# Attention recurrence: new sections of the value sums, new place of the fold, another GpSimd share, dots ordered by step residue

## The chip, the cores and the metric

The kernel runs on 1 core of one Trainium2 chip. The metric is the device time of one execution, in microseconds (us). Before the change the median of 3 runs is 4234.2 us (4232.59 to 4241.68).

## The reference, cut to what matters

An audio tower layer on `x` (64 sequences, 125 positions, 128 channels, fp32): a gated linear recurrence, an attention with fast weights, and a small fp8 feed-forward. The change touches the second half of the attention, a recurrence over the 64 entries of the first axis. For each of 126 positions ("bsz") and 8 heads it is:

```python
def rec_step(carry, inp):
    R, h = carry
    zt, kt, vt, bt = inp
    qh = jax.nn.softmax(h, axis=-1)
    v_old = jnp.einsum('bhij,bhj->bhi', R, kt)
    R = R + (bt * (vt - v_old))[..., :, None] * kt[..., None, :]
    h = zt + jnp.einsum('bhij,bhj->bhi', R, qh)
    return ((R, h), h)
_, hs = jax.lax.scan(rec_step, (R0, h0), (z, rk, rv, rbeta))
```

The kernel has rewritten it: the corrected values y(s) of all 64 steps are computed beforehand, without h. What is left is h(t) = z(t) + sum over s <= t of y(s) * (k(s) . softmax(h(t-1))). So step t needs t+1 dot products with the keys so far (the history) and a sum of t+1 value vectors weighted by them, and it needs h(t-1) first.

## The kernel before, in words

Three stages follow one another: the gated recurrence and the attention's setup (which writes keys, values y and z to scratch in HBM), `recurrence` (lines 1037 to 1361), and `finish`. The change lies wholly in `recurrence`.

It makes 2 passes (`Fori(0, NPASS)`), each over 64 of the 128 padded positions. In a pass the 64 positions times 8 heads are split into two groups g = 0, 1 of four heads (half a partition index and two heads each). The groups have no dependency on each other; a *slot* is one (step t, group g), and the slots (0,0), (0,1), (1,0), ... follow one another in each engine's written order: 128 slots a pass, 256 in all. Every engine has its own instruction stream, and the order in it is written out by hand; engines meet only at semaphores. A slot of step t has n = t+1 history entries in p = ceil(n/4) *pieces* of four entries, so 8 slots a pass have the same p (4 steps, 2 groups).

What a slot (t, g) does:

- ACT (`exponentials`, L1236): the exponentials of h(t-1) and their sum, for each of two heads. Needs the row maxima `nm` (DVE, L1272), which the *fold* of (t-1, g) is followed by.
- PE `turn` (L1164): transposes the exponentials; ACT copies them into place (L1244, `qstat`).
- PE `cross` (L1180): 16 matmuls (32 records) of 8n columns, in two halves xh, into `xdots`: dot products of all pairs of four positions.
- DVE mask (L1318, one per half): multiplies by `own`, which keeps only each position's own.
- PE `gather` (L1189): picks the dots out of the masked rows and puts history entry 4m+s4 on partitions 32*s4 and up, column m, of `dots`.
- ACT (L1248): if the slot has pieces for GpSimd, it copies the dots to SBUF (`coef`), since GpSimd works from there. The DVE waits for this copy too before its own products of such a slot.
- Products: for each piece one `tensor_tensor` of 128x512 elements, on DVE (L1290) or GpSimd (L1358), as `plan` says.
- PE `mix` (L1204): 4 matmuls (8 records) per piece add the product into `hsum`. They wait for the piece.
- DVE `fold` (L1303, two instructions): h(t) = hsum / den + z(t), then the maxima (L1272).

The pieces of a slot are cut into four sections A1, A2, B1, B2 (`cut`, L1059). PE's written order in slot k is: cross(k), mix B1 of slot k-1, gather(k), mix B2 of k-1, mix A1 of k, turn(k+1), mix A2 of k. DVE's is: reciprocal, two masks of k, its products of B2 of k-1, its products of A1 of k, fold of k-1 (or fold before A1, if B2 is empty), its products of A2 and B1 of k. So turn(k+1), which needs the exponentials that follow the fold of k-1, stands behind the sum A1 in PE's queue, and cross(k+1) behind A2.

SP stores h after each step and loads z four steps ahead (L1148, L1131). At the start of a pass it issues the loads of the keys and of the values y (32 issues of L1141); the DVE waits for the first of them, and at t = 16 for the rest.

Of the kernel before, what the change touches and what calls it, by code (L numbers as in the profile page):

```python
# [26 lines left out]
N = 64  # L27
# [1009 lines left out]
def recurrence(nc, k_scr, y_scr, z_scr, ident):  # L1037
# [33 lines left out]
    DVES, POOLS = before(N, "dve"), before(N, "pool")  # L1071
    COEFS = sum("pool" in p for p in plans)

    with ExitStack() as c:
# [81 lines left out]
        def _(pe):  # L1156
            pe.wait_ge(s_mask, 6)
            pe.wait_ge(s_set, 3 + 2 * SLOTS)
            with pe.Fori(0, NPASS) as p:
# [10 lines left out]
                def cross(t, g):  # L1170
                    n = t + 1
                    if t == 0:
                        pe.wait_ge(s_k, p * 64 + 64)
                    pe.wait_ge(s_qs[g], p * (2 * N) + 2 * t + 2)
                    for xh in range(2):
                        for odd in range(2):
                            for xt in range(4):
                                x = xh * 8 + xt * 2 + odd
                                at = 32 * x if odd else 32 * x + 16
                                ins = pe.matmul(xb[g][xh][32 * xt:32 * xt + 32, 0:8 * n], qs[g][:, at:at + 32],  # L1180
                                                ks[:, :, x, 2 * g:2 * g + 2, 0:n], start=not odd, stop=bool(odd))
                        ins.then_inc(s_x[g], 1)

                def gather(t, g):
                    n = t + 1
                    for xh in range(2):
                        pe.wait_ge(s_xm[g], p * (2 * N) + 2 * t + xh + 1)
                        for s4 in range(min(4, n)):
                            ins = pe.matmul(dots_of(g)[32 * s4:32 * s4 + 32, :, :, 0:-(-(n - s4) // 4)],  # L1189
                                            pick[:, 0:32] if xh else pick[:, 16:48],  # L1190
                                            xm[g][xh][:, 0:8 * n].rearrange("p (j s) -> p j s", j=8)[:, :, s4::4],
                                            start=not xh, stop=bool(xh))
                    ins.then_inc(s_d[g], 1)
# [59 lines left out]
        def _(dve):  # L1253
# [11 lines left out]
            for g in groups:  # L1265
                dve.memset(dq[g][:, 0:8 * NM], 0.0).then_inc(s_mask, 1)
            dve.wait_ge(s_mask, 6)
            dve.wait_ge(s_set, 3 + 2 * SLOTS)
            with dve.Fori(0, NPASS) as p:
# [4 lines left out]

                def multiply(t, g, part):
                    order = plans[t]
                    for m in sections[t][part]:
                        if order[m] != "dve":
# [33 lines left out]
                for k, (t, g) in enumerate(slots):  # L1312
                    n = t + 1
                    dve.wait_ge(s_exp[g], p * (2 * N) + 2 * t + 2)
                    dve.reciprocal(rden[g][:, :], den[g][:, :]).then_inc(s_rden[g], 1)
                    for xh in range(2):
                        dve.wait_ge(s_x[g], p * (2 * N) + 2 * t + xh + 1)
                        dve.tensor_tensor(xm[g][xh][:, 0:8 * n].rearrange("p (j s) -> p j s", j=8),  # L1318
                                          xb[g][xh][:, 0:8 * n].rearrange("p (j s) -> p j s", j=8),
                                          own[:, :, None].broadcast_to([128, 8, n]), ALU.mult).then_inc(s_xm[g], 1)  # L1320
                    if k:
                        multiply(*slots[k - 1], B2)
                        late = len(sections[slots[k - 1][0]][B2]) > 0
# [338 lines left out]
```

## Time and profile before

| | us |
|---|---|
| median of 3 runs | 4234.2 |
| the profiled execution | 4234.69 |
| its span, first to last instruction | 4232.9 |
| mean granted TensorE clock | 0.834 of 2.4 GHz |
| busy: PE / DVE / GpSimd / ACT | 2983.3 / 3012.2 / 2089.8 / 1357.1 |
| DVE busy in 1900 to 2955 us (the first pass) | 630.36 |

Times of an instruction are those of its engine; a row of the timeline merges neighbours of one kind ("x6") and gives the start, then the duration of all of them. A row of windows gives the length of a stretch, then for each engine the busy time and the number of instructions, then the granted TensorE clock. The stretches used below begin and end where SP stores h after a step, so one of them holds 4 steps (8 slots) of one p.

### The profile page before, as it was taken

The numbers are of one execution on the slowest core, as the hardware profiler recorded it, in microseconds if no ns is written. First come the engines' busy times: TensorE is split into PE (matmuls) and PEld (weight loads), VectorE is DVE, ScalarE is ACT, GpSimd is POOL, SyncE is SP. The second block draws the span as 40 slices with busy tenths as digits, with TensorE's granted clock in tenths as the row PEclk, the third lists the DMA queues.
The fourth block names the chain that finished last, engine by engine and source line by source line (L and its number), as shares of the span: only waits on it lengthen the run. The fifth ranks groups of instructions, "written<-read, shape, count | busy, mean of one in ns | idle before, by whom it ended". The sixth has DMA issues, their size and how long they took to land. (4 is left out here: it accounts for less than half of the span.)

```text
span 4232.9 us, 149307 instructions
## 1 busy us (share of the span) xinstructions
PE 2983.3 (70%) x58961; PEld 1976.1 (47%) x58961; DVE 3012.2 (71%) x7524; ACT 1357.1 (32%) x3765; POOL 2089.8 (49%) x3245
## 2 busy tenths in 40 slices
PE   3326777777777777764777788888467778888782
PEld 1114555556665565652444444444244444444381
DVE  6988888988888898863445566777344556777665
ACT  2224444444454454432222222111222222211141
POOL 4546666766676676650122345555012234555504
PEclk7667888888888888875578999999568899999995
DMA  1000111111111111127000000000600000000151
GB/s 37 15 6 19 39 40 38 35 38 38 38 43 36 35 38 38 40 53 173 24 18 18 17 20 18 15 18 26 167 24 20 17 19 18 17 15 18 38 168 39
DMA packets 130412, 162.13 MB, mean 38 GB/s; under 512 B 17536, under 2 KB 94032, under 8 KB 128688
## 3 DMA queue, kind: packets, MB, share of 16 engines
q1 hardware_dynamic: 129712, 152.41, 13.4%
q8 instruction: 486, 7.96, 0.8%
q14 instruction: 214, 1.75, 0.1%
HBM read 76.92 MB, written 75.43 MB: 36 GB/s over the span
## 5 line engine op out<-in xcount | busy, mean ns | idle before, releaser
L1358 POOL TENSOR_TENSOR yprod<-ys,coef 128x512 f32<-128x512 f32 (+3 forms) x784 | 806.5, 1060 | 1290.0 <-ACT coef L1248 1290.0
L1204 PE MATMUL hsum<-yprod,fold 128*32 128x128 f32 x17408 | 801.6, 294 | 197.5 <-DVE yprod L1290 189.9
L1290 DVE TENSOR_TENSOR yprod<-ys,dots 128x512 f32<-128x512 f32 (+3 forms) x1392 | 871.7, 677 | 37.2 <-DMA ys<-y_scr 24.1
L1318 DVE TENSOR_TENSOR xmask<-xdots,own 128x8 f32<-128x8 f32 (+56 forms) x512 | 219.6, 429 | 758.8 <-PE xdots L1180 757.5
L1204 PEld LDWEIGHTS hsum<-yprod,fold 128*32 128x32 f32 x17408 | 436.6, 114 | 508.4 <-DVE yprod L1290 410.9
L1180 PE MATMUL xdots<-ks,qstat 128*32 128x8 f32 (+31 forms) x8192 | 596.4, 444 | 98.1 <-ACT qstat L1244 58.6
L1003 POOL TENSOR_TENSOR xi<-xi,prod 128x112 f32<-128x112 f32 (+29 forms) x992 | 400.0, 403 | 77.7
L1180 PEld LDWEIGHTS xdots<-ks,qstat 128*32 128x32 f32 x8192 | 260.0, 133 | 368.4 <-issue 161.8
L575 PE MATMUL bank<-rhs,xexp 64*64 64x64 f32 x8192 | 333.6, 251 | 137.3 <-POOL xexp L1010 80.0
L999 POOL TENSOR_TENSOR prod<-lt,xi 128x112 f32<-128x112 f32 (+29 forms) x992 | 360.7, 364 | 83.4 <-DVE lt L878 8.4
L575 PEld LDWEIGHTS bank<-rhs,xexp 64*64 64x64 f32 x8192 | 320.1, 165 | 155.7 <-issue 155.4
L1236 ACT ACTIVATE expo<-hring,nm 128x64 f32<-128x64 f32 x504 | 171.1, 340 | 523.8 <-DVE nm L1272 522.7
L1248 ACT ACTIVATE coef<-dots 128x128 f32<-128x128 f32 x224 | 62.2, 278 | 841.8 <-PE dots L1189 841.8
L1244 ACT ACTIVATE qstat<-dots 64x128 f32<-64x128 f32 x512 | 200.0, 391 | 253.3 <-PE dots L1164 247.0
L1164 PE MATMUL dots<-ident,expo 128*64 128x64 f32 x2048 | 135.6, 261 | 205.1 <-ACT expo L1236 205.1
L960 DVE TENSOR_TENSOR xi<-xi,prod 128x80 f32<-128x80 f32 (+11 forms) x736 | 248.5, 338 | 26.9 <-DVE prod L956 1.9
L575 PE MATMUL bank<-yi,cexp 64*64 64x64 f32 x4096 | 172.9, 262 | 89.9 <-issue 89.9
L956 DVE TENSOR_TENSOR prod<-lt,xi 128x80 f32<-128x80 f32 (+11 forms) x736 | 218.3, 297 | 25.2
L673 PE MATMUL bank<-wsT,nT 128*128 128x512 f32 x512 | 232.0, 596 | 0.0
L1028 POOL TENSOR_TENSOR kt<-ek,cc 128x512 f32<-128x512 f32 x192 | 195.0, 1045 | 72.0 <-DVE cc L939 72.0
L1164 PEld LDWEIGHTS dots<-ident,expo 128*64 128x64 f32 x2048 | 96.1, 160 | 280.6 <-ACT expo L1236 273.7
L575 PEld LDWEIGHTS bank<-yi,cexp 64*64 64x64 f32 x4096 | 169.3, 176 | 114.0 <-issue 114.0
(208 smaller groups left out, 4831.6 us busy)
## 6 DMA issues: line engine op xcount, KB each, us to landing
k_scr<-rT SPq DMA_DIRECT2D x64, 256.0 KB, 2.2
y_scr<-yf SPq DMA_DIRECT2D x128, 128.0 KB, 2.3
z_scr<-zf SPq DMA_DIRECT2D x128, 128.0 KB, 2.3
ks<-k_scr SPq DMA_DIRECT2D x8, 2048.0 KB, 14.4
zring<-z_scr SPq DMA_DIRECT2D x128, 128.0 KB, 2.1
z_scr<-hring SPq DMA_DIRECT2D x128, 128.0 KB, 1.7
hrows<-z_scr SPq DMA_DIRECT2D x126, 128.0 KB, 2.6
ys<-y_scr SPq DMA_DIRECT2D x32, 384.0 KB, 13.9
```

The source lines that it names most:

```text
L575: ins = pe.matmul(out[rows, :], lhsT[rows, :], rhs_[rows, :], start=True, stop=True)
L673: pe.matmul(b.t[:, :], nT[g][:, :], wsT[:, k * HD:(k + 1) * HD], start=True, stop=True).then_inc(b.full, 1)
L956: chain(dve.tensor_tensor(to, lt[:, s, s + 1:B][:, :, None].broadcast_to([128, n, m]), xi[:, s, CB:s + 1][:, None, :].broadcast_to([128, n ...
L960: chain(dve.tensor_tensor(xi[:, s + 1:B, CB:s + 1], xi[:, s + 1:B, CB:s + 1], to, ALU.subtract))
L999: pool.tensor_tensor(to, lt[:, s, s + 1:B][:, :, None].broadcast_to([128, n, m]), xi[:, s, 0:m][:, None, :].broadcast_to([128, n, m]), ALU ...
L1003: pool.tensor_tensor(xi[:, s + 1:B, 0:m], xi[:, s + 1:B, 0:m], to, ALU.subtract).then_inc(s_psol, 1)
L1164: ins = pe.matmul(dq[g][D * b:D * b + D, 128 + D * r:128 + D * r + D], ex[g][:, D * r:D * r + D], ident[:, :].rearrange("p (m b) -> p b m" ...
L1180: ins = pe.matmul(xb[g][xh][32 * xt:32 * xt + 32, 0:8 * n], qs[g][:, at:at + 32], ks[:, :, x, 2 * g:2 * g + 2, 0:n], start=not odd, stop=b ...
L1204: ins = pe.matmul(ac[g][32 * q:32 * q + 32, 0:2 * D], fold4[:, rows_of(t + 1, m) // 32 - 1, :], yp[g][m % SLOTS][:, 2 * D * q:2 * D * q + ...
L1290: dve.tensor_tensor(yp[g][m % SLOTS][rows, :].rearrange("p (q r d) -> p q r d", q=4, r=2), ys[rows, :, m, 2 * g:2 * g + 2, :], dots_of(g)[ ...
L1318: dve.tensor_tensor(xm[g][xh][:, 0:8 * n].rearrange("p (j s) -> p j s", j=8), xb[g][xh][:, 0:8 * n].rearrange("p (j s) -> p j s", j=8), ow ...
L1358: pool.tensor_tensor(yp[g][m % SLOTS][rows, :].rearrange("p (q r d) -> p q r d", q=4, r=2), ys[rows, :, m, 2 * g:2 * g + 2, :], scale[:, : ...
```

## The change

`plan` chooses another share for GpSimd (none below 6 pieces, then 0.38, from 12 pieces on 0.46), `cut` other sections, and `fold_at` places the fold: -1 ahead of the reciprocal and the masks of the next slot (previous slot below 5 pieces), 0 behind the masks and ahead of all products, 1 (previous slot of 12 pieces or more) behind one DVE product of the slot itself. Worked out, with D for a piece of DVE and P for one of GpSimd, sections A1 | A2 | B1 | B2:

```
 p   before                     after
 1   D                          - | D
 2   D | D                      - | DD
 3   DD | P                     D | DD
 4   D | D | P | D              D | DDD
 5   DD | P | P | D             D | DD | DD
 6   D | DP | P | DD            D | DPP | DD
 7   DD | PP | D | DD           D | DPP | DDP
 8   DD | PP | DD | PD          D | DPPD | DPD
 9   DD | PP | DD | PDD         D | DPPDD | PDD
10   DDP | PD | DP | DPD        D | DPPDD | PDPD
11   DDP | PDD | PD | PDD       D | DPPDDP | DPDD
12   DDPP | DDP | DP | DDP      DDPP | DDP | DP | DPP
13   DDP | PDD | PDP | DDPD     DDP | PDDP | DPD | DPP
14   DDP | PDDP | DPD | DPDD    DDP | PDDP | DPD | DPDP
15   DDPP | DDPD | PDD | PDDP   DDPP | DDPD | PDD | PDPP
16   DDPPD | DPDP | DDP | DDPD  DDPPD | DPDP | DDP | DDPP
```

The cross matmuls now write each of 8 keys' dots at a distance of 64 elements; the mask reads them from PSUM with a step of four elements (16 bytes) and writes them packed by step residue, `32 * ceil(n/4)` elements instead of 8n; gather then reads a packed run where it read every fourth element. Four memsets of `xdots` (128x512, PSUM) are added to the DVE's preparation. GpSimd's first wait for the values moves from t = 16 to the first slot with a share (t = 20).

```diff
-        shared = int(pieces * 0.42)
+        shared = 0 if pieces < 6 else round((0.38 if pieces < 12 else 0.46) * pieces)
...
-        b2, b1, a2 = (round(0.28 * p), round(0.2 * p), round(0.25 * p)) if p >= 4 else (0, 0, p // 2)
-        ends = [p - b2 - b1 - a2, p - b2 - b1, p - b2, p]
+        if p < 5:
+            a1, b1, b2 = int(p > 2), 0, 0
+        elif p < 12:
+            a1, b1, b2 = 1, round(0.36 * p), 0
+        else:
+            b1, b2 = round(0.2 * p), round(0.25 * p)
+            a1 = p - round(0.27 * p) - b1 - b2
+        ends = [a1, p - b1 - b2, p - b2, p]
...
+    def fold_at(p):
+        return -1 if p < 5 else int(p >= 12)
...
+        def by_key(b):
+            return b[:, :].rearrange("p (j s) -> p j s", j=8)
+        def by_step(rows, m):
+            return rows[:, 0:32 * m].rearrange("p (j s m) -> p j s m", j=8, s=4)
...
-  ins = pe.matmul(xb[g][xh][32 * xt:32 * xt + 32, 0:8 * n], qs[g][:, at:at + 32],
+  ins = pe.matmul(by_key(xb[g][xh])[32 * xt:32 * xt + 32, :, 0:n], qs[g][:, at:at + 32],
...
-  ins = pe.matmul(dots_of(g)[32 * s4:32 * s4 + 32, :, :, 0:-(-(n - s4) // 4)],
+  ins = pe.matmul(dots_of(g)[32 * s4:32 * s4 + 32, :, :, 0:-(-n // 4)],
...
-                  xm[g][xh][:, 0:8 * n].rearrange("p (j s) -> p j s", j=8)[:, :, s4::4],
+                  by_step(xm[g][xh], -(-n // 4))[:, :, s4, :],
...
+                for xh in range(2):
+                    dve.memset(xb[g][xh][:, :], 0.0).then_inc(s_mask, 1)
...
-                    n = t + 1
+                    m4 = -(-(t + 1) // 4)
+                    at = fold_at(len(plans[slots[k - 1][0]])) if k else None
+                    if at == -1:
+                        fold(*slots[k - 1])
                     dve.wait_ge(s_exp[g], p * (2 * N) + 2 * t + 2)
                     dve.reciprocal(rden[g][:, :], den[g][:, :]).then_inc(s_rden[g], 1)
...
-  dve.tensor_tensor(xm[g][xh][:, 0:8 * n].rearrange("p (j s) -> p j s", j=8),
-                    xb[g][xh][:, 0:8 * n].rearrange("p (j s) -> p j s", j=8),
-                    own[:, :, None].broadcast_to([128, 8, n]), ALU.mult).then_inc(s_xm[g], 1)
+  dve.tensor_tensor(by_step(xm[g][xh], m4),
+                    by_key(xb[g][xh])[:, :, 0:4 * m4].rearrange("p j (m s) -> p j s m", s=4),
+                    own[:, :, None, None].broadcast_to([128, 8, 4, m4]), ALU.mult).then_inc(s_xm[g], 1)
                     if k:
-                        multiply(*slots[k - 1], B2)
-                        late = len(sections[slots[k - 1][0]][B2]) > 0
-                        if not late:
-                            fold(*slots[k - 1])
-                    multiply(t, g, A1)
-                    if k and late:
-                        fold(*slots[k - 1])
-                    multiply(t, g, A2)
-                    multiply(t, g, B1)
+                        multiply(*slots[k - 1], sections[slots[k - 1][0]][B2])
+                    todo = [m for part in (A1, A2, B1) for m in sections[t][part]]
+                    if at is not None and at >= 0:
+                        own_products = [m for m in todo if plans[t][m] == "dve"]
+                        front = todo.index(own_products[at]) if at else 0
+                        multiply(t, g, todo[:front])
+                        fold(*slots[k - 1])
+                        todo = todo[front:]
+                    multiply(t, g, todo)
```

## Rows read from the trace of the kernel before

**Rows 1.** Windows: the first pass; and the page's costliest groups: the mask.
```profile
1900.00:2955.00 1055.00, 804.74 (x15824) 452.11 (x15824) 630.36 (x1473) 231.11 (x881) 413.72 (x415) 0.85 0.13 34
...
L1318 DVE TENSOR_TENSOR xmask<-xdots,own 128x8 f32<-128x8 f32 (+56 forms) x512 | 219.6, 429 | 758.8 <-PE xdots L1180 757.5
```

**Rows 2.** Windows: stretches of 8 slots of 1, 6, 10, 13 and 16 pieces.
```profile
1939.60:1973.85 34.25, 17.83 (x426) 11.75 (x426) 13.51 (x52) 10.74 (x42) 0.00 (x0) 0.50 0.99 176
...
2175.67:2233.88 58.21, 42.29 (x844) 25.41 (x840) 32.25 (x82) 14.59 (x56) 17.33 (x17) 0.86 0.07 20
...
2435.28:2500.59 65.31, 51.95 (x1096) 28.36 (x1088) 42.28 (x97) 14.65 (x56) 32.83 (x33) 1.00 0.06 19
...
2638.66:2714.77 76.11, 64.05 (x1288) 33.94 (x1280) 53.46 (x113) 14.75 (x56) 41.45 (x42) 1.00 0.06 16
...
2873.08:2954.60 81.52, 69.24 (x1392) 36.26 (x1384) 61.06 (x121) 13.04 (x49) 46.82 (x46) 1.00 0.04 11
```

**Rows 3.** Timeline, one slot of 16 pieces (start, duration, engine, line, tiles).
```profile
2933.32 0.69 DVE L1318 TENSOR_TENSOR xmask<-xdots,own 128x512 f32<-128x512 f32 x1 [1.02 <-PE xdots L1180]
...
2933.93 3.66 DVE L1290 TENSOR_TENSOR yprod<-ys,dots 128x512 f32<-128x512 f32 x6
...
2935.24 6.15 POOL L1358 TENSOR_TENSOR yprod<-ys,coef 128x512 f32<-128x512 f32 x6 [4.79 <-ACT coef L1248]
...
2937.51 0.47 DVE L1303 SCALAR_TENSOR_TENSOR hring<-hsum,rden,zring 128x64 f32<-128x64 f32 x2
...
2939.16 0.45 PE L1164 MATMUL dots<-ident,expo 128*64 128x64 f32 x8 [1.03 <-ACT expo L1236]
...
2940.56 3.64 PE L1180 MATMUL xdots<-ks,qstat 128*32 128x512 f32 x32
```

**Rows 4.** Timeline, mix of one slot of 12 pieces whose products began at 2626.86.
```profile
2627.59 0.43 PE L1204 MATMUL hsum<-yprod,fold 128*32 128x128 f32 x8
...
2630.08 0.16 PEld L1204 LDWEIGHTS hsum<-yprod,fold 128*32 128x32 f32 x8 [0.32 <-POOL yprod L1358]
```

**Rows 5.** Timeline, one slot of 6 pieces.
```profile
2217.13 0.80 PE L1189 MATMUL dots<-xmask,pick 128*32 128x48 f32 x16
...
2217.43 1.87 DVE L1290 TENSOR_TENSOR yprod<-ys,dots 128x512 f32<-128x512 f32 x3
...
2219.25 0.47 DVE L1303 SCALAR_TENSOR_TENSOR hring<-hsum,rden,zring 128x64 f32<-128x64 f32 x2
```

**Rows 6.** Timeline, one slot of 1 piece.
```profile
1941.07 0.66 PE L1204 MATMUL hsum<-yprod,fold 128*32 128x128 f32 x8 [1.29 <-DVE yprod L1290]
...
1941.65 0.70 PE L1164 MATMUL dots<-ident,expo 128*64 128x64 f32 x8
...
1943.23 0.63 PE L1180 MATMUL xdots<-ks,qstat 128*32 128x16 f32 x32 [0.89 <-ACT qstat L1244]
...
1943.71 0.39 DVE L1318 TENSOR_TENSOR xmask<-xdots,own 128x16 f32<-128x16 f32 x2 [2.28 <-PE xdots L1180]
...
1944.02 0.68 DVE L1303 SCALAR_TENSOR_TENSOR hring<-hsum,rden,zring 128x64 f32<-128x64 f32 x2
```

**Rows 7.** Groups by shape, PE, slots of 16 pieces (2873 to 2954 us).
```profile
L1204 PE MATMUL hsum<-yprod,fold 128*32 128x128 f32 x1000 | 38.4, 277 | 4.6 <-DVE yprod L1290 4.5 <-POOL yprod L1358 0.2
L1189 PE MATMUL dots<-xmask,pick 128*32 128x128 f32 x76 | 7.5, 399 | 0.0
```

**Rows 8.** Groups by shape, DVE, instructions whose operand has a large inner step.
```profile
L960 DVE TENSOR_TENSOR xi<-xi,prod 128x23 f32<-128x23 f32 x64 | 34.7, 542 | 2.2
...
L1262 DVE TENSOR_REDUCE fold<-ident 128x32 f32<-128x128 f32 x1 | 0.4, 368 | 0.0
...
L1262 DVE TENSOR_REDUCE fold<-ident 128x32 f32<-128x96 f32 x1 | 0.3, 256 | 0.0
```

**Rows 9.** SP's timeline and a window (last figures: clock, DMA share, GB/s), start of pass 1.
```profile
1958.50 0.49 SPq L1131 DMA_DIRECT2D zring<-z_scr  x1
...
1965.00:1970.00 5.00, 2.19 (x64) 1.51 (x56) 1.65 (x6) 1.24 (x5) 0.00 (x0) 0.50 0.95 228
```

More of the change, by code:

```diff
@@ L1072, in recurrence @@
     COEFS = sum("pool" in p for p in plans)
+    first_shared = min(t for t in range(N) if "pool" in plans[t])
+    assert first_shared >= 16
     with ExitStack() as c:
@@ L1156, in _ @@
         def _(pe):
-            pe.wait_ge(s_mask, 6)
+            pe.wait_ge(s_mask, 10)
             pe.wait_ge(s_set, 3 + 2 * SLOTS)
@@ L1266, in _ @@
                 dve.memset(dq[g][:, 0:8 * NM], 0.0).then_inc(s_mask, 1)
-            dve.wait_ge(s_mask, 6)
+                for xh in range(2):
+                    dve.memset(xb[g][xh][:, :], 0.0).then_inc(s_mask, 1)
+            dve.wait_ge(s_mask, 10)
             dve.wait_ge(s_set, 3 + 2 * SLOTS)
@@ L1273, in find_max, with multiply @@
                                       ).then_inc(s_max[g], 1)
-                def multiply(t, g, part):
+                def multiply(t, g, pieces):
                     order = plans[t]
-                    for m in sections[t][part]:
+                    for m in pieces:
                         if order[m] != "dve":
@@ L1317, in _ @@
                         dve.wait_ge(s_x[g], p * (2 * N) + 2 * t + xh + 1)
-                        dve.tensor_tensor(xm[g][xh][:, 0:8 * n].rearrange("p (j s) -> p j s", j=8),
-                                          xb[g][xh][:, 0:8 * n].rearrange("p (j s) -> p j s", j=8),
-                                          own[:, :, None].broadcast_to([128, 8, n]), ALU.mult).then_inc(s_xm[g], 1)
+                        dve.tensor_tensor(by_step(xm[g][xh], m4),
+                                          by_key(xb[g][xh])[:, :, 0:4 * m4].rearrange("p j (m s) -> p j s m", s=4),
+                                          own[:, :, None, None].broadcast_to([128, 8, 4, m4]), ALU.mult
+                                          ).then_inc(s_xm[g], 1)
                     if k:
-                        multiply(*slots[k - 1], B2)
-                        late = len(sections[slots[k - 1][0]][B2]) > 0
-                        if not late:
-                            fold(*slots[k - 1])
-                    multiply(t, g, A1)
-                    if k and late:
+                        multiply(*slots[k - 1], sections[slots[k - 1][0]][B2])
[4 more added lines that the diff above has]
+                        multiply(t, g, todo[:front])
                         fold(*slots[k - 1])
-                    multiply(t, g, A2)
-                    multiply(t, g, B1)
-                multiply(*slots[-1], B2)
+                        todo = todo[front:]
+                    multiply(t, g, todo)
+                multiply(*slots[-1], sections[N - 1][B2])
                 fold(*slots[-1])
@@ L1347, in _ @@
                         continue
-                    if t == 16:
+                    if t == first_shared:
                         pool.wait_ge(s_y1, p * 256 + 256)
```

## The prediction

> **What bounds it now.** I read the windows first: the two passes of the recurrence take about 1055 us each, half of the kernel, and only they change [rows 1]. Then the windows by number of pieces p: a slot takes 34.25/8 = 4.3 us at p = 1 (4.8 from the second step on, once both groups run), 7.3 at p = 6, 8.2 at 10, 9.5 at 13, about 10.5 at 16; no engine is busy all the time (at p = 10 PE 80%, DVE 65%) [rows 2]. Then the page's groups: the DVE's masks stand idle for 758.8 us, nearly all for the cross matmuls [rows 1]. So the limit is a chain, not an engine, and the timeline gives its links.
>
> At 16 pieces [rows 3]: the second mask starts 2933.32; six products (3 of B2 of the slot before, 3 of A1) run 2933.93 to 2937.59, one per 3.66/6 = 0.61; fold 2937.51; then maxima and exponentials; turn 2939.16 (fold + 1.65); cross 2940.56 (turn + 1.40); the next mask follows the cross. Call M the moment the products can begin (second mask + 0.6). Turn comes at M + 5.23 with 6 products ahead of the fold, and in general at M + 0.61 x D + 1.65, D being the DVE products of B2 and A1. At 6 pieces D = 3: 2217.43 to 2219.25 is 1.82 = 3 x 0.61 [rows 5]. The slot time is that plus turn-to-cross and the cross's own time. What can shorten it is a fold with fewer products ahead.
>
> **Part 1: fold after one own product, p = 12 to 16.** New times, relative to M:
> - Fold: the DVE products of B2 (2, or 1 at p = 12, 13, 15), one of A1, then the fold. The first of A1 waits for the coefficient copy; GpSimd's start shows that at 2935.24 = M + 1.3 for p = 16, some 1.1 for p = 12 to 14 [rows 3]. PE must also have summed B2: last product end (M + 0.67 or 1.28), 0.43 alone for a piece [rows 4], about 0.22 for each further one. Fold at M + 1.75 (p = 12, 13), 1.9 (14), 1.8 (15), 2.15 (16). The exponentials allow turn 1.65 later.
> - But turn stands behind A1 in PE's queue, and A1's later products now come after the fold and maxima (0.70 from fold to next product [rows 3]). p = 16: third product starts 2.15 + 0.70 + 0.61 = 3.46, ends 4.13, its sum 0.43: turn 4.6. p = 12 and 15: A1 = DDPP, GpSimd's second piece ends two times 1.03 after the start [rows 3]; before it is seen at 2630.08 = M + 3.2, sum done M + 3.65 [rows 4]: turn 3.65 and 3.8. p = 13: turn 3.5. p = 14: 3.9.
> - Before: D = 4, 5, 5, 4, 6 give 4.04, 4.68, 4.68, 4.07, 5.23. Gains 0.4, 1.15, 0.8, 0.25, 0.6 = 3.2 us, times 16 slots each (8 a pass, 2 passes) = **51 us**. What is late next is A1 in PE's queue (p = 14, 16) or GpSimd's second piece (12, 15). Cross is 1.4 behind turn, and A2's last piece is ready just within that.
>
> **Part 2: fold ahead of the products, B2 empty, p = 5 to 11.** Let C be the end of the cross matmuls; M is about C + 0.1 + the mask, C + 0.4 to 0.55. B1 (2 to 4 pieces, now 0.43 to 0.86) stands ahead of gather; the fold can start at C + 0.55 to 1.0. Gather (0.80 with its wait [rows 5]) ends C + 1.0 to 1.45; copy 0.35 more. First product C + 1.4 to 1.8, end + 0.67, its sum 0.43: turn at C + 2.55 to 3.0, where fold + 1.65 is earlier. Cross = the later of turn + 1.36 (1.58 at half clock [rows 6]) and A2 summed: A2's last GpSimd piece (2 pieces at p = 6 to 10: coefficients + 2.1 + 0.3; 3 at p = 11) or last DVE product (p = 9, 10).
>
> | p | cross before, C + | after, C + | gain |
> |---|---|---|---|
> | 5 | 5.75 | 4.35 | 1.4 |
> | 6 | 5.2 | 3.9 | 1.3 |
> | 7 | 5.8 | 4.2 | 1.6 |
> | 8 | 5.5 | 4.35 | 1.15 |
> | 9 | 5.95 | 4.6 | 1.35 |
> | 10 | 5.9 | 4.75 | 1.15 |
> | 11 | 6.0 | 5.2 | 0.8 |
>
> The before column is M - C + 0.61 D + 1.65 + 1.36, with D = 3 at p = 6 and 8 (and 0.3 for the coefficient wait at p = 5 and 8), 4 otherwise from p = 7 on. Sum 8.75 x 16 = **140 us**. Next late: A2.
>
> **Part 3: fold ahead of the masks, no GpSimd, p = 1 to 4.** Before, at p = 1, the order is turn 1941.65, cross 1943.23, masks 1943.71, fold 1944.02, and the next turn waits for that fold: 4.6 to 4.8 a slot [rows 6]. After, the fold of k-1 runs beside cross(k), and turn(k+1) only waits for gather(k). From a product's start: end 0.67, sum 0.72 to 1.4, fold and maxima with the reciprocal to 2.28, both masks to 2.65, gather to 3.0, next product 3.05 (turn, copies and cross fit beside this: 1.58 + 0.5). p = 1: 3.05 for 4.8; and by the same links with one product, one sum and wider matmuls more, p = 2: 3.75 for 4.9; p = 3: 4.85 for 5.9; p = 4: 5.8 for 6.65 (the times of before are from the three windows between the first two of rows 2). Gain 0.85 x 16 = 14 at p = 4 and 1.05 x 16 = 17 at p = 3. At p = 1 a transfer cuts in: the fold of t = 4 needs the z that SP issues at 1958.50, behind the 32 issues of values, and the DMA engines are 95% busy until 1970 [rows 9]. So that fold cannot come before about 1969, where it now is near 1978.6 (half a step behind the store of t = 3, which ends the first window at 1973.85 [rows 2]): 9.5 gained and no more, not 15. Then 8 slots x 1.15 = 9.2. Both, twice: 37. Together **68 us**.
>
> **Part 4: the dots' order.** Gather's matmul of 128 columns takes 399 ns, mix's of 128 columns 277 [rows 7]; the one reads every fourth element, the other a packed run. The packed read should take 0.12 x 2 records = 0.24 us off a half gather at p = 16, half at p = 8. It is off the path where a fold or A1 decides; I take it as already in the rounding of part 2 and as nothing elsewhere. Bounds: 0 and 256 x 0.12 = 31 us more.
> The Trainium skill (Advanced Engine Details and Errata, Memory Cachelines) says that SBUF is read in lines of 16 bytes and that an access which goes to a new line each time pays; by that rule, the trace agrees for the gather's read. The same section says that PSUM's lines are 8 bytes and any non-contiguous pattern there slows matmuls; applied to the mask's new read, it would cost the DVE what I price in rival 2.
> The mask's cost: on average 12 elements of padding x 1.04 ns (512 elements take 0.69 us [rows 3], the mean mask of 260 takes 0.429 [rows 1]) x 256 = **3 us**. Its step of 16 bytes in PSUM is not shown by any row. DVE reads with an inner step of 128 bytes in SBUF: 96 elements 256 ns, as the mask's 96 would take; 128 elements 368 [rows 8]. I take 0 extra, the value of the nearest row; the bounds are a little below 0 and rival 4.
> The cross writes packed runs at a distance of 256 bytes; 0, bounded by the gather, which already writes runs with gaps. The four memsets (about 0.55 each by the rate of 512 elements) lie under the 9 us in which the DVE waits for GpSimd's memsets. GpSimd's 784 products become 816 and DVE's 1392 become 1360; neither engine is the limit (57% and 75% at p = 16 [rows 2]).
>
> **Sum.** 4234.7 (profiled execution; the median is 0.5 lower) - 51 - 140 - 68 + 3 = 3978.7, against the median **3978**.
>
> **Rivals.**
> 1. *PE's clock rises too.* Up to p = 9 part of the slots run at the lower level (0.50 at p = 1, 0.86 at p = 6, 1.00 at p = 10 [rows 2]), and stretches with a denser PE have the higher. All stretches become denser. If the half of it is gained, about 40 cross times of 1 us a pass (at half clock a cross takes up to twice), 60 us in all: 3918. Against: at p = 1 to 4 waits remain.
> 2. *The mask's PSUM read is slowed as the gather's was.* Excess there 122 ns / 128 = 0.95 ns per column. The mean mask has 32 x 8.5 = 272 elements: 0.26 us of the second mask on the path, x 256 = 66: 4044. For it: the same step of 16 bytes. Against: rows 8.
> 3. *A1 and A2 in PE's queue take back half of parts 1 and 2*, since GpSimd's first piece or the copy comes later than I lay it out: 4234 - 68 - 96 + 3 = 4073. For it: after the change PE waits for A2 at nearly every p. Against: each wait was laid out from rows.
> 4. *The mask pays per element as the column update of line 960 does*: 542 ns for 23 elements [rows 8], where by the mask's rate 23 elements would take about 180, is 15.7 ns per element. On 272 elements that is 4.3 us a mask, and over 8 us a slot: over 6000 us. It makes the kernel slower than before from 256/(256 x 0.272) = 3.7 ns per element on. Against: that row reads and writes with the step, and the reductions beside it pay little.
> 5. *The fold's place does nothing*, because the exponentials are not what turn waits for. Then 4234. Against: turn follows fold by 1.65 everywhere.
>
> **How the numbers follow.** Forecast 0.50 (3935 to 4025 of its own), rival 1 0.13, rival 2 0.14, rival 3 0.16, rival 4 0.04, rival 5 0.03. Range 3905 to 4085: it takes in rivals 1 to 3. Faster by over 0.2% (about 8 us, what a measurement here can tell from no change): 0.93; within it 0.03; slower 0.04.
>
> **What would show it.** Between the end of the second mask and the fold: one product and about 2 us at p = 16, none at p = 8. Slot times of about 3 us at p = 1 (with one DVE wait for z of some 5 us at t = 4), 7.0 at p = 10, 8.4 at 13, 9.9 at 16. Gather of 128 columns near 280 ns. The mask of 512 elements at 0.69 us; at 1.2 it is rival 2. Clocks of 1.00 from p = 5 on would be rival 1. PE waiting for GpSimd ahead of turn or cross for more than 0.3 us a slot would be rival 3. The prediction is wrong if the slots with p = 5 to 11 don't shorten by at least 0.6 us.

## The result, and the profile after

The changed kernel takes 3893.97 us (median of 4, 3892.3 to 3894.64), the kernel before 4237.18 in the same runs (median of 4, 4232.59 to 4241.68). The ratio is 0.9189, 95% interval 0.9174 to 0.9205. The profiled execution took 3894.64 us with a span of 3892.9, and the mean granted clock rose from 0.834 to 0.862. The forecast was 3978 with a range from 3905: the direction and the mechanism held, the gain was 343 us where 256 were forecast, and the time lies 11 us under the range.

The page of the kernel after: engines' busy time, and the group of the mask (busy, mean ns, idle before it, what ended that).
```profile
PE 2741.0 (70%) x58961; PEld 1928.6 (50%) x58961; DVE 3008.9 (77%) x7496; ACT 1347.2 (35%) x3717; POOL 2118.1 (54%) x3277
...
L1343 DVE TENSOR_TENSOR xmask<-xdots,own 128x32 f32<-128x32 f32 (+15 forms) x512 | 220.9, 438 | 337.6 <-PE xdots L1200 335.9
```
DVE is as busy as before (3009 against 3012), and its masks cost what they cost (220.9 against 219.6 us), but they stand idle for 338 us and not 759 [rows 1]. The work is the same; the chain between the cross matmuls is shorter. PE's busy time fell from 2983 to 2741 us at the same number of matmuls (58961), a first sign that they ran at a higher clock or read faster.

Windows of the kernel after, from one fold to the fold 8 slots later, for 1, 5, 8, 10, 12, 13 and 16 pieces (the last one has 7 slots); columns as in [rows 2], the third figure from the end being the granted clock.
```profile
1935.24:1971.42 36.18, 19.94 (x492) 13.19 (x488) 14.74 (x57) 12.31 (x48) 0.00 (x0) 0.50 1.03 187
...
2081.04:2122.32 41.28, 30.44 (x782) 21.57 (x776) 35.27 (x87) 12.71 (x49) 2.08 (x2) 0.96 0.09 28
...
2209.39:2256.41 47.02, 36.57 (x968) 25.78 (x968) 38.07 (x89) 14.89 (x56) 24.73 (x24) 1.00 0.09 25
...
2307.24:2361.89 54.65, 44.47 (x1100) 29.43 (x1096) 43.92 (x97) 14.84 (x56) 32.89 (x32) 1.00 0.07 22
...
2423.99:2494.07 70.08, 57.99 (x1228) 33.52 (x1227) 45.72 (x97) 14.74 (x56) 49.06 (x49) 0.98 0.06 18
2494.07:2563.73 69.66, 59.28 (x1296) 34.27 (x1293) 50.89 (x105) 14.92 (x56) 49.48 (x50) 1.00 0.06 18
...
2713.52:2782.14 68.62, 57.23 (x1228) 32.08 (x1224) 50.82 (x100) 11.14 (x42) 48.73 (x48) 1.00 0.03 9
```
The reader sees slots of 4.5, 5.2, 5.9, 6.8, 8.8, 8.7 and 9.8 us, and a clock of 0.96 at 5 pieces and 1.00 at 8. Before, the windows of 5 and of 8 pieces were:
```profile
2120.65:2183.08 62.43, 46.12 (x776) 28.18 (x776) 27.00 (x73) 14.52 (x56) 16.45 (x17) 0.64 0.06 19
...
2308.27:2373.09 64.82, 47.91 (x968) 27.41 (x968) 37.74 (x91) 14.58 (x56) 24.90 (x25) 0.92 0.06 18
```
that is 7.8 and 8.1 us a slot at clocks of 0.64 and 0.92. Windows of this kind laid over all p and both passes give the mean time of a slot (us); the gain times 16 is the gain of all slots of that p:

| p | before | after | gain | forecast |
|---|---|---|---|---|
| 1 | 4.77 | 4.52 | 0.25 | 0.6 |
| 2, 3, 4 | 5.01, 6.05, 6.80 | 3.73, 4.62, 5.07 | 1.28, 1.43, 1.73 | 1.15, 1.05, 0.85 |
| 5, 6, 7 | 7.67, 7.17, 8.38 | 5.24, 5.27, 5.72 | 2.43, 1.90, 2.66 | 1.4, 1.3, 1.6 |
| 8, 9 | 8.10, 8.71 | 5.88, 6.35 | 2.22, 2.36 | 1.15, 1.35 |
| 10, 11 | 8.19, 8.62 | 6.83, 7.76 | 1.36, 0.86 | 1.15, 0.8 |
| 12, 13 | 8.78, 9.55 | 8.75, 8.71 | 0.03, 0.84 | 0.4, 1.15 |
| 14, 15, 16 | 10.15, 9.77, 10.06 | 9.26, 9.46, 9.81 | 0.89, 0.31, 0.25 | 0.8, 0.25, 0.6 |

By parts: p = 1 to 4 gave 75 us (68 forecast), p = 5 to 11 gave 221 (140), p = 12 to 16 gave 37 (51): 332, and 8 more lie at the ends of the passes. So the miss is nearly all in p = 5 to 9, where the clock had been low. The slots of 3 pieces differ between the passes, 4.97 us at a clock of 0.59 in the first and 4.27 at 0.90 in the second, so single windows at 1 to 5 pieces are read with care.

The chain itself is seen in a slot of 8 pieces of the kernel after (timeline; start, duration, engine, line).
```profile
2235.66 1.93 PE L1200 MATMUL xdots<-ks,qstat 128*32 128x256 f32 x32
...
2238.07 0.41 PE L1209 MATMUL dots<-xmask,pick 128*32 128x64 f32 x16
...
2238.32 0.48 DVE L1325 SCALAR_TENSOR_TENSOR hring<-hsum,rden,zring 128x64 f32<-128x64 f32 x2 [0.23 <-PE hsum L1224]
...
2238.89 3.09 POOL L1384 TENSOR_TENSOR yprod<-ys,coef 128x512 f32<-128x512 f32 x3 [2.75 <-ACT coef L1268]
...
2239.03 3.07 DVE L1312 TENSOR_TENSOR yprod<-ys,dots 128x512 f32<-128x512 f32 x5
...
2240.12 0.45 PE L1184 MATMUL dots<-ident,expo 128*64 128x64 f32 x8
...
2241.51 1.29 PE L1200 MATMUL xdots<-ks,qstat 128*32 128x256 f32 x20
```
With C = 2237.59, the end of the cross: fold C + 0.73, first product C + 1.44, turn C + 2.53, next cross C + 3.92. The forecast had the fold from C + 0.55, the product at C + 1.4 to 1.8, turn at C + 2.55 to 3.0 and the cross at C + 4.35. The fold does stand ahead of every product; fold and product came within their ranges, turn just before its own, and the cross 0.43 us sooner. The gather takes 0.41 us with its two halves back to back, where 0.80 was laid out by [rows 5]. (Back to back but still strided, in experiment 1 below, it takes 0.65.)

### The profile page after: what moved, and what is told of

It is laid out like the page before. It is cut to its first block and busy times, and to the rows that moved or that the text cites. A ratio compares the mean times of both kernels' runs of the same rounds, so it can differ in the third digit from the quotient of the medians.

```text
span 3892.9 us, 149073 instructions
## 1 busy us (share of the span) xinstructions
PE 2741.0 (70%) x58961; PEld 1928.6 (50%) x58961; DVE 3008.9 (77%) x7496; ACT 1347.2 (35%) x3717; POOL 2118.1 (54%) x3277
## 5 line engine op out<-in xcount | busy, mean ns | idle before, releaser
L1384 POOL TENSOR_TENSOR yprod<-ys,coef 128x512 f32<-128x512 f32 (+3 forms) x816 | 836.6, 1058 | 922.4 <-ACT coef L1268 922.4
L1224 PE MATMUL hsum<-yprod,fold 128*32 128x128 f32 x17408 | 702.0, 284 | 304.3 <-DVE yprod L1312 297.2
L1312 DVE TENSOR_TENSOR yprod<-ys,dots 128x512 f32<-128x512 f32 (+3 forms) x1360 | 843.8, 680 | 63.6 <-PE dots L1209 26.5
L1200 PE MATMUL xdots<-ks,qstat 128*32 128x8 f32 (+31 forms) x8192 | 527.1, 402 | 61.1 <-DMA ks<-k_scr 31.8
L1343 DVE TENSOR_TENSOR xmask<-xdots,own 128x32 f32<-128x32 f32 (+15 forms) x512 | 220.9, 438 | 337.6 <-PE xdots L1200 335.9
L1200 PEld LDWEIGHTS xdots<-ks,qstat 128*32 128x32 f32 x8192 | 238.7, 120 | 273.7 <-issue 147.4
L1268 ACT ACTIVATE coef<-dots 128x128 f32<-128x128 f32 x176 | 48.8, 277 | 671.6 <-PE dots L1209 671.6
L1010 POOL TENSOR_TENSOR xexp<-xT,half 128x512 f32<-128x512 f32 x64 | 83.7, 1329 | 275.9 <-PE bank L575 145.0
L1325 DVE SCALAR_TENSOR_TENSOR hring<-hsum,rden,zring 128x64 f32<-128x64 f32 x512 | 121.9, 280 | 94.5 <-PE hsum L1224 90.4
```

The source lines that it names most:

```text
L1200: ins = pe.matmul(by_key(xb[g][xh])[32 * xt:32 * xt + 32, :, 0:n], qs[g][:, at:at + 32], ks[:, :, x, 2 * g:2 * g + 2, 0:n], start=not odd, ...
L1224: ins = pe.matmul(ac[g][32 * q:32 * q + 32, 0:2 * D], fold4[:, rows_of(t + 1, m) // 32 - 1, :], yp[g][m % SLOTS][:, 2 * D * q:2 * D * q + ...
L1312: dve.tensor_tensor(yp[g][m % SLOTS][rows, :].rearrange("p (q r d) -> p q r d", q=4, r=2), ys[rows, :, m, 2 * g:2 * g + 2, :], dots_of(g)[ ...
L1343: dve.tensor_tensor(by_step(xm[g][xh], m4), by_key(xb[g][xh])[:, :, 0:4 * m4].rearrange("p j (m s) -> p j s m", s=4), own[:, :, None, None ...
L1384: pool.tensor_tensor(yp[g][m % SLOTS][rows, :].rearrange("p (q r d) -> p q r d", q=4, r=2), ys[rows, :, m, 2 * g:2 * g + 2, :], scale[:, : ...
```

## The experiments

The two kernels above are called "before" and "after". All ratios are against the kernel before, run beside each. Its median was 4230 to 4237 us in the four sets of runs, so between kernels of different sets differences under some 7 us are not read.

**1. The schedule alone: after with the dots in the old order.** Cross, mask and gather as before; sections, fold and share as after.
```
- ins = pe.matmul(by_key(xb[g][xh])[32*xt:32*xt+32, :, 0:n], ...
+ ins = pe.matmul(xb[g][xh][32*xt:32*xt+32, 0:8*n], ...
-   by_step(xm[g][xh], -(-n // 4))[:, :, s4, :],
+   xm[g][xh][:, 0:8*n].rearrange("p (j s) -> p j s", j=8)[:, :, s4::4],
```


> The changed kernel with the dots in the order of before (strided gather, mask without padding); schedule, share and fold are the new ones. Theory A (the packed gather is worth the time in which gather stands on the path): with the fold first (5 to 11 pieces) the first product and GpSimd wait for the second gather; 399 to 279 ns at 128 columns, about half of that at 7 or 8 pieces, two records twice, so 0.2 us a slot on 112 slots, less elsewhere: 3894 + 25 = about 3919. Theory B (the extra gain is all clock): 3894 within 8. Theory C (both): up to 3940, with a granted clock below that of the changed kernel.

3909.31 us (3897.58 to 3913.11), ratio 0.9221 [0.9203, 0.9238]. That is nearest to theory A, at 15 us where 25 were expected; the granted clock (0.860 for 0.862) gives nothing to theory C.

**2. The dots' order alone: before with the new cross, mask and gather.** The reverse edit in the kernel before.


> The kernel before with only the dots' order of the change (packed gather, padded mask). Before, products of the slot before stand between the second mask and the first product that needs the dots, except at 3 to 8 pieces, where it waits 0.2 to 0.4 us for the coefficients. Theory A: 5 to 15 us faster than 4237 (4222 to 4232), since the gather is mostly hidden by other products. Theory B: no change (4237 within 8).

4237.95 us, ratio 1.0009 [0.9999, 1.0018]: no change. Windows of the first experiment, 8 and 10 pieces:
```profile
2209.58:2257.85 48.27, 38.71 (x976) 27.00 (x968) 38.38 (x90) 14.87 (x56) 24.78 (x24) 1.00 0.08 25
...
2310.01:2366.44 56.43, 46.77 (x1104) 30.75 (x1096) 44.40 (x97) 14.74 (x56) 32.92 (x32) 1.00 0.07 21
```
They are 6.03 and 7.05 us a slot, against 5.88 and 6.83 of after. So the packed gather is worth 0.15 to 0.3 us a slot at 8 to 11 pieces once the fold stands ahead, since then the gather is on the path, and nothing in the old schedule. Over the kernel it is about 15 us (the intervals of the two ratios just overlap, so between 0 and 27). The schedule brings the other 325 or so.

**3. The clock alone: before, with two idle matmuls in PE's wait ahead of turn, steps 12 to 39.** The schedule is untouched; the matmuls write a tile whose contents are overwritten.
```
  def turn(t, g):
+     if 12 <= t < 40:
+         for _ in range(2):
+             pe.matmul(xb[g][0][:, 0:128], ident[:, :], ident[:, :], start=True, stop=True)
```


> The kernel before with two idle matmuls of 128 columns (identity by identity, result never read) in PE's wait ahead of each turn of steps 12 to 39; all else as before. They fill a wait of 1.1 to 1.4 us with 0.5 us of work (0.9 at the lower clock). Theory clock (about 70 us of the gain came from PE's clock staying at the higher level at 4 to 9 pieces, since the denser schedule keeps it busy): the granted clock in 2066 to 2443 us goes from 0.62 to 0.92 towards 1.00 and the time falls by 40 to 70 us, to about 4180. Rival (the clock follows, but a slot's length does not hang on it): the clock rises, the time stays within 10 us or rises by up to 10.

4171.2 us, ratio 0.9847 [0.9831, 0.9864]: 64 us less for added work. Windows of 5, 8 and 9 pieces:
```profile
2117.28:2171.22 53.94, 39.91 (x808) 25.88 (x808) 26.86 (x73) 14.52 (x56) 16.49 (x17) 0.93 0.07 21
...
2286.13:2346.17 60.04, 48.31 (x1000) 29.57 (x1000) 37.74 (x90) 14.58 (x56) 24.87 (x25) 1.00 0.07 20
2346.17:2409.73 63.56, 53.56 (x1064) 31.08 (x1064) 41.83 (x98) 14.58 (x56) 25.70 (x26) 1.00 0.06 19
```
At 5 pieces the granted clock went from 0.64 to 0.93 and the slot from 7.80 to 6.74 us; at 8 from 0.92 to 1.00 and from 8.10 to 7.50. At 10 pieces, where the clock was 1.00 already, the idle matmuls stand in every wait too and the slot stays at 8.20 us:
```profile
2409.73:2475.30 65.57, 56.24 (x1120) 31.74 (x1120) 42.96 (x99) 14.62 (x56) 32.84 (x33) 1.00 0.06 18
```
So they cost nothing and gain nothing there but through the clock. From 12 pieces on, without them, nothing moved. At 3 and 4 pieces it lost 0.34 and gained 0.49 us. This is the old schedule near the full clock, and it splits the gain at 5 to 11 pieces: 6.65, 6.86, 7.43, 7.50, 7.94, 8.20 and 8.54 us to 5.24, 5.27, 5.72, 5.88, 6.35, 6.83 and 7.76 is 10.1 us, times 16 = 161 for the change at that clock (some 13 of them the packed gather's); the remaining 59 us are clock, as the old schedule prices it.

**4. The values' loads spread out: after, with the 16 large loads of y issued two a step.** They had all been issued at the start of a pass.
```
+ rest = [(s4, q) for s4 in range(4) for q in range(4)]
  ...  (in the loop over steps)
+ for s4, q in rest[2 * t:2 * t + 2]:
+     load_y(4, NM, s_y1, s4, q)
```


> The changed kernel with the 16 large loads of values issued two a step (steps 0 to 7) behind the step's store, instead of all at the start of a pass. Theory fetch (PE's three waits of 2.3, 4.1 and 4.2 us at the start of each pass, which nothing in the program releases, are instruction fetches behind the loads in the DMA engines): they vanish, 2 x 10 = 20 us less, 3874. Rival (they come from elsewhere, as from the sequencer's own pace): no change. Rival 2: the loads come too late for step 16 or delay z: slower by up to 20.

3877.87 us (3869.94 to 3881.9), ratio 0.9151 [0.9136, 0.9166]: 16 us better than after. PE's timeline of after in the first steps shows what stood there:
```profile
1944.23 0.50 PE L1200 MATMUL xdots<-ks,qstat 128*32 128x16 f32 x19 [2.34 <-issue]
...
1954.64 0.32 PE L1200 MATMUL xdots<-ks,qstat 128*32 128x24 f32 x9 [4.06 <-issue]
...
1965.19 0.28 PE L1200 MATMUL xdots<-ks,qstat 128*32 128x32 f32 x3 [4.22 <-issue]
```
Three times PE stops in the middle of a cross for 2.3 to 4.2 us, and the profile names no engine or semaphore that it waited for. Windows of the experiment, 1 and 2 pieces:
```profile
1934.05:1959.07 25.02, 19.71 (x492) 13.26 (x488) 14.88 (x58) 12.32 (x48) 0.00 (x0) 0.50 0.62 140
1959.07:1992.28 33.21, 25.93 (x585) 17.88 (x576) 19.66 (x65) 12.40 (x48) 0.00 (x0) 0.50 0.69 148
```
The stops are gone, the DMA share falls from 1.03 to 0.62, and a slot of one piece takes 3.13 us, near the 3.05 that the chain of products laid out. Slots of two pieces got slower (4.13 for 3.73), with loads now beside them. The kernel before pauses behind the same matmuls, the 23rd and the 26th of their cross, but for 0.4 and 0.7 us only, though its DMA share is 0.90 there:
```profile
1957.15 0.53 PE L1180 MATMUL xdots<-ks,qstat 128*32 128x24 f32 x23 [0.89 <-ACT qstat L1244]
1958.05 0.33 PE L1180 MATMUL xdots<-ks,qstat 128*32 128x24 f32 x9 [0.38 <-issue]
...
1968.05 0.28 PE L1180 MATMUL xdots<-ks,qstat 128*32 128x32 f32 x3 [0.66 <-issue]
```
And in each of the three stops of after the profile's DMA view has one packet on the instruction queue q8 (in 1941.0 to 1942.5, 1950.5 to 1952.5 and 1961 to 1963 us) and none on it between them. So the stop belongs to a place in PE's instructions, and what differs is how soon PE gets there and how busy the DMA engines are. That it is PE's fetch of its next instructions, behind the loads, fits all of this and stays an inference: no row names the releaser.

**5. The old place of the fold in the new schedule.**
```
- if at == -1:
-     fold(*slots[k - 1])
- front = todo.index(own_products[at]) if at else 0
+ front = len(sections[t][A1]) if len(sections[slots[k - 1][0]][B2]) else 0
```


> The changed kernel with the fold placed by the rule of before: behind the masks (below 12 pieces, so it moves only at 1 to 4 pieces) and behind all products of A1 (from 12 pieces on). Theory place (the fold's place itself carries parts 1 and 3): at 2 to 4 pieces about 1 us a slot is lost again (45 us), from 12 pieces on 0.0 to 0.3 us a slot (13 us), since A1 in PE's queue is late anyway: 3894 + 58 = 3952. Rival sections (the new sections carry the gain and the fold's place is hidden behind them): within 15 us of 3894.

3919.35 us, ratio 0.9255 [0.9239, 0.9271]: 25 us lost, between the 58 of the theory and the 15 of the rival. Windows of 2 and of 12 pieces:
```profile
1973.71:2010.52 36.81, 26.03 (x588) 18.61 (x589) 20.14 (x66) 12.35 (x48) 0.00 (x0) 0.51 0.10 31
...
2437.85:2505.54 67.69, 58.60 (x1224) 32.12 (x1224) 44.99 (x98) 14.76 (x56) 49.09 (x49) 1.00 0.06 18
```
The loss is at 1 to 4 pieces (4.83, 4.60, 5.10 and 5.28 for 4.52, 3.73, 4.62 and 5.07), mostly at 2; at 3 pieces part of it is clock. At 12 pieces the old place is the better one, 8.46 us for 8.75 (8.58 where after's code has no dip of the clock, as in experiments 4 and 9), at 13 the worse, 8.78 for 8.71, and at 16 it is 9.63 for 9.81. So from 12 pieces on it is not the fold after one own product that gains. At 5 to 11 pieces this experiment changes nothing, as B2 is empty in both and the fold stands ahead of the products either way: the gain there is that of the new sections, B2 empty and A1 of one piece. No run separates these two.

**6. The old share of GpSimd in the new schedule.**
```
- shared = 0 if pieces < 6 else round((0.38 if pieces < 12 else 0.46) * pieces)
+ shared = int(pieces * 0.42)
```


> The changed kernel with GpSimd's share of before (0.42 of the pieces, rounded down, from 3 pieces on); sections, fold and dots new. Theory share-low: at 3, 4 and 5 pieces a GpSimd piece (1.06 us behind the copy) stands in A2, which cross waits for: 0.3 to 0.8 us a slot, 25 us; from 12 pieces on one DVE product more in place of a GpSimd one: 0 to 0.3 us: 3894 + 30 = 3924 in all. Rival (the share is of no weight): 3894 within 8.

3949.67 us, ratio 0.9327 [0.9311, 0.9342]: 56 us lost where 30 were expected. The window of 12 pieces:
```profile
2428.81:2508.06 79.25, 65.78 (x1228) 38.62 (x1224) 49.85 (x105) 14.67 (x56) 40.70 (x41) 0.87 0.05 16
```
44 us of the loss lie at 12 to 16 pieces (9.8, 9.1, 10.0, 9.8, 10.1 us for 8.8, 8.7, 9.3, 9.5, 9.8), and 11 at 1 to 4, where I had put 25. Part of the 44 is clock: it is 0.87 at 12 pieces, 0.96 to 0.98 at 13, 14 and 16, and in the second pass the slots of 12 pieces go from 8.9 us to 10.2 as it falls. At 15 pieces, with the clock at 1.00 in both, the old share costs 0.35 us. With the old share the new sections and fold are 8 us slower than the kernel before from 12 pieces on. The new share in the old sections was not run.

**7. The sections of 5 to 11 pieces for all p from 5 on**, with a share of 0.42 from 12 on, B2 empty and the fold ahead of the products.
```
- elif p < 12:
+ elif p < 99:
      a1, b1, b2 = 1, round(0.36 * p), 0
```


> The changed kernel with the scheme of 5 to 11 pieces carried on to 16: A1 of one piece, B1 of 0.36 of them, B2 empty, the fold ahead of all products, share 0.42. Theory (turn is late because A1 is long; the step from 7.76 us at 11 pieces to 8.75 at 12 is the change of scheme): 0.2 to 0.5 us less a slot from 12 pieces on, 3894 - 28 = 3866. Rival (5 or 6 pieces in B1 ahead of gather and the fold, 0.22 us each, and A2 of 7 to 9 pieces ahead of cross cost as much): 3890 to 3930.

3891.41 us (3886.24 to 3893.99), ratio 0.9186 [0.9169, 0.9203]: the sum is unchanged, as the rival had it, not the 28 us less of the theory, but the windows (12 and 14 pieces) are not:
```profile
2420.52:2484.51 63.99, 53.26 (x1229) 32.74 (x1224) 49.80 (x105) 14.86 (x56) 40.98 (x40) 1.00 0.07 19
...
2552.80:2628.78 75.98, 62.35 (x1360) 36.16 (x1352) 55.88 (x114) 14.83 (x56) 49.11 (x48) 1.00 0.06 17
```
8.00 us a slot at 12 (8.75 in after), 8.54 at 13 (8.71), then 9.50, 9.97 and 10.08 at 14 to 16 (9.26, 9.46, 9.81). At 14 and 16 GpSimd's number of pieces is the same as in after. The border between the two schemes belongs at 14.

**8. A short A1 from 12 pieces on: two pieces ahead of turn.**
```
- a1 = p - round(0.27 * p) - b1 - b2
+ a1 = 2
```


> The changed kernel with A1 cut to two pieces from 12 pieces on (the rest goes to A2); the fold stays behind one product. Theory queue (turn waits in PE's queue for the sum of A1: at 12 pieces three pieces are summed together when the second product is there, 0.8 us from its end to turn): turn comes 0.2 to 0.6 us sooner, 3894 - 20 = 3874. Rival A2 (cross waits for A2 by then, which grows by what A1 loses): 3894 within 8.

3880.79 us (3876.84 to 3882.81), ratio 0.9166 [0.9151, 0.9182]: 13 us better than after (10 by the two ratios). One slot of 12 pieces in the timeline of after:
```profile
2465.02 0.68 DVE L1312 TENSOR_TENSOR yprod<-ys,dots 128x512 f32<-128x512 f32 x1
...
2466.69 0.48 DVE L1325 SCALAR_TENSOR_TENSOR hring<-hsum,rden,zring 128x64 f32<-128x64 f32 x2
...
2467.40 2.47 DVE L1312 TENSOR_TENSOR yprod<-ys,dots 128x512 f32<-128x512 f32 x4
...
2468.14 0.86 PE L1224 MATMUL hsum<-yprod,fold 128*32 128x128 f32 x24 [1.06 <-DVE yprod L1312]
...
2468.93 0.45 PE L1184 MATMUL dots<-ident,expo 128*64 128x64 f32 x8
```
and the same slot in this experiment:
```profile
2460.55 0.68 DVE L1312 TENSOR_TENSOR yprod<-ys,dots 128x512 f32<-128x512 f32 x1
...
2463.66 0.43 PE L1224 MATMUL hsum<-yprod,fold 128*32 128x128 f32 x8 [1.06 <-DVE yprod L1312]
...
2464.01 0.45 PE L1184 MATMUL dots<-ident,expo 128*64 128x64 f32 x8
```
In after, turn comes at M + 3.91 (M = 2465.02): A1's second product waits behind the fold and the maxima, ends at about M + 3.1, and then three pieces are summed (24 matmuls, 0.86 us). Here only one sum (8 matmuls, 0.43 us) stands between that product and turn, which comes at M + 3.46 (M = 2460.55); it now waits for the exponentials, which stand 1.8 us behind the fold. Slots of 12, 13 and 14 pieces take 8.28, 8.57 and 9.13 us.

**9. The clock again, in the kernel after: one idle matmul between cross and gather, steps 2 to 21.**
```
  cross(t, g)
+ if 2 <= t < 22:
+     pe.matmul(xb[1 - g][0][:, 0:128], ident[:, :], ident[:, :], start=True, stop=True)
```


> The changed kernel with one idle matmul of 128 columns (result never read) between cross and gather of steps 2 to 21, where PE waits for the mask; all else as changed. Theory clock (at 1 to 5 pieces the changed kernel still runs partly at the lower level, where a slot of 3 pieces takes 4.99 against 4.01 us and one of 5 pieces 5.97 against 4.99): the higher level comes a step or two earlier, 10 to 25 us less: 3877. Rival (the filler does not fill enough, or stands on the path itself, 0.2 to 0.4 us a slot on 80 slots): 3894 to 3915.

3893.31 us (3889.93 to 3900.56), ratio 0.9202 [0.9186, 0.9217]: no gain, so the theory (3877) failed. Windows of 3 and of 5 pieces:
```profile
2003.17:2036.19 33.02, 25.47 (x684) 16.08 (x681) 25.01 (x74) 12.33 (x48) 0.00 (x0) 1.00 0.11 35
...
2075.43:2121.14 45.71, 33.66 (x792) 22.51 (x792) 35.26 (x88) 12.71 (x50) 2.07 (x2) 0.96 0.08 25
```
At 3 pieces the clock is 1.00 and the slot 4.13 us (in after 4.97 in the first pass, 4.27 in the second), as hoped; at 5 it is 5.71 at the same 0.96 that after had at 5.16. What was won is given back at 5 and 6 pieces. The idle matmul's own place in the queue is part of that: in the second pass of experiment 11, which has it too, slots of 5 and 6 pieces run wholly at 1.00 and take 5.52 and 5.40 us.
```profile
2938.31:2982.44 44.13, 32.09 (x792) 21.61 (x792) 35.26 (x87) 12.72 (x50) 2.08 (x2) 1.00 0.09 26
2982.44:3025.63 43.19, 32.43 (x844) 22.98 (x844) 31.72 (x80) 14.74 (x56) 17.60 (x17) 1.00 0.09 28
```
Without it they took 5.16 at 0.96 and 5.27 at 1.00, so it costs 0.36 us a slot or more at 5 pieces. The rest is dips: 6.27 us at 0.86 in the second pass.

**10. What helped, together:** the spread loads of 4, the scheme of 5 to 11 pieces up to 13 with a share of 0.42 there, and A1 of two pieces from 14 on.


> The three edits that were faster by themselves, put together: loads of values two a step; the scheme of 5 to 11 pieces with a share of 0.42 also at 12 and 13 pieces (8.00 and 8.54 us a slot there, against 8.75 and 8.70); A1 of two pieces from 14 pieces on. If they add up: 3894 - 16 (loads) - 15 (12 and 13 pieces) - 5 (14 to 16) = about 3856. Rival (the loads' gain and the clock's dips at 1 to 4 pieces do not add): up to 3880.

3853.23 us (3845.46 to 3857.57), ratio 0.9108 [0.9091, 0.9124]: 41 us better than after (34 by the two ratios), the best version found, and 3 us from the 3856 expected if the gains add. Its windows of 12 and of 14 pieces:
```profile
2411.93:2475.96 64.03, 53.29 (x1229) 32.74 (x1224) 49.80 (x106) 14.86 (x56) 41.02 (x40) 1.00 0.07 19
...
2544.74:2617.72 72.98, 62.25 (x1356) 36.01 (x1352) 55.07 (x113) 14.88 (x56) 49.75 (x49) 1.00 0.06 17
```
8.00 and 9.12 us a slot: the times of experiments 7 and 8 at their p.

**11. The same with the idle matmul of 9.**


> The combined kernel with the filler of one idle matmul between cross and gather in steps 2 to 21. Theory clock: 10 to 25 us less than the combined kernel, about 3840. Rival (the filler on the path): equal to the combined kernel or slower by up to 20.

3861.64 us (3857.69 to 3866.46), ratio 0.9133 [0.9118, 0.9149]: not better than without, so the idle matmul has no place in the new schedule.

## Why the prediction was right and wrong

**What bounds it** was read rightly: a chain and no engine. The masks' idle time fell by 421 us while the busy time of DVE stayed.

**Part 2 (p = 5 to 11)** held in mechanism: the fold ahead of all products, each link within its laid-out time or just before it. Near the full clock the change gave 161 us for 140. More than half of the 21 is the packed gather, which I had "taken as already in the rounding": 0.15 to 0.3 us a slot at 8 to 11 pieces by experiment 1.

**The step that failed is the clock.** Rival 1 had the mechanism and the stretch (60 us, chance 0.13), and the sum left it out. That its size is right as well is in part luck: its own terms, 40 cross times of 1 us in each of two passes, are 80. The sum was made from slots as they stood, at clocks of 0.64 to 0.92 at 5 to 9 pieces, and assumed that the clock stays what it was while PE's waits were being shortened. It read 0.96 at 5 pieces and 1.00 from 6 to 11 in the first pass. Experiment 3 shows the effect by itself: 64 us by clock alone in the old schedule, at the same p. The argument that I held against it, that waits remain at 1 to 4 pieces, was true and beside the point: the 60 us lay at 5 to 9. With the clock in the sum, at 60 us, the forecast would have been 3918, 24 us above the measured time.

**Part 1 (p = 12 to 16)** gave 37 us for 51, and for another reason than the one given. The turn at 12 pieces was mis-sized: I let it wait for GpSimd's second piece (M + 3.2) and priced one sum (0.43); it waited for A1's second product, now behind the fold, and for three sums (0.86): M + 3.91 for 3.65. In the kernel before it came at M + 4.04 (M = 2626.86):
```profile
2630.90 0.45 PE L1164 MATMUL dots<-ident,expo 128*64 128x64 f32 x8 [0.39 <-ACT expo L1236]
```
So turn gained 0.13 us for 0.4. The slot gained 0.03, since one slot a pass stands in a dip of the clock (9.7 us, window at 0.98); where the same code ran at 1.00, in experiments 4 and 9, it gained 0.20. Experiment 5 shows that the fold's new place is no gain there at all, and experiment 6 that the gain at these p is not had without the larger share of GpSimd. I had said that neither engine was the limit and gave the share no term of its own; without it 44 us are lost at 12 to 16 pieces, some of them through the clock.

**Part 3 (p = 1 to 4)** gave 75 for 68, with both parts off. At one piece I had the fold of t = 4 wait for z. In the trace it waits 0.95 us for PE and not for z:
```profile
1971.42 0.48 DVE L1325 SCALAR_TENSOR_TENSOR hring<-hsum,rden,zring 128x64 f32<-128x64 f32 x2 [0.95 <-PE hsum L1224]
```
The loads do set the time there, as I held, but through PE's stops (10.6 us in the three rows above); with the loads spread the slot takes the 3.1 us of the chain. At 3 and 4 pieces the gain was 1.43 and 1.73 for 1.05 and 0.85; at 4 pieces half a microsecond of this may be clock (6.80 to 6.31 us in experiment 3, which lost 0.34 at 3 pieces).

**Part 4.** Groups by shape of the kernel after (16 pieces):
```profile
L1224 PE MATMUL hsum<-yprod,fold 128*32 128x128 f32 x912 | 32.7, 276 | 11.3 <-DVE yprod L1312 11.2
...
L1343 DVE TENSOR_TENSOR xmask<-xdots,own 128x512 f32<-128x512 f32 x12 | 8.3, 692 | 14.1 <-PE xdots L1200 14.1
...
L1209 PE MATMUL dots<-xmask,pick 128*32 128x128 f32 x96 | 4.6, 279 | 0.0
```
The gather of 128 columns takes 279 ns, as the mix does (276), and not 399 [rows 7]. The mask of 512 elements takes 692 ns with the new read of PSUM, as before [rows 3]: rivals 2 and 4 fall. The Trainium skill (Advanced Engine Details and Errata, Memory Cachelines) has a line of 16 bytes for SBUF, which the gather bears out. Its rule for patterns in PSUM that are not contiguous is stated for matmuls; it does not show in this read by VectorE, whose 512 elements take 692 ns either way.

**Rival 3** (A1 and A2 take back half) came true only at 12 to 16 pieces, where at most the 14 us missing from part 1 are its. **Rival 5** holds in one place, the fold from 12 pieces on.

Put together: 256 forecast, + 59 clock and + 21 schedule and gather at 5 to 11, - 14 at 12 to 16, + 7 at 1 to 4, + 3 for the mask's padding, which the slot times hold already, and + 8 at the ends of the passes is 340, the difference of the two profiled executions (4234.69 - 3894.64).

## What to carry to other kernels

Where rows show a granted clock between the two levels, a change that cuts PE's waits moves the clock as well: price the slots at the full level and put that in the sum, not among the rivals. A few idle matmuls in a wait measure what it is worth before anything is rebuilt. When the engine that sums in a written order stands ahead of the critical instruction, count all the pieces that it must sum there, not the last one; and when a helper engine's share is changed together with a schedule, try each alone, as the other's gain may hang on it.

## What was not expected of the hardware

Two idle matmuls of 128 columns in a wait made a kernel of 4235 us 64 us faster, through a granted clock of 0.93 for 0.64 at 5 pieces; in the denser schedule one idle matmul brought 1.00 at 3 pieces, for 0.59 and 0.90 in the two passes, and no gain in all.

Matmuls stopped for 2.3 to 4.2 us in the midst of a row of 32, with no releaser in the profile, while loads held the DMA engines at a share of 1.03; the same loads spread out, at a share of 0.62, left no such stop. In the slower kernel before, the same places cost 0.4 and 0.7 us.
